# Moving one wait of TensorE and one multiplication from VectorE to GpSimd in a three-block decoder layer

**Profiler page.** One profiled execution on the slowest core, in us unless ns is written; L12 is line 12 of the kernel. 1 busy time (PEld: TensorE's weight loads), 2 busy tenths in 40 slices (PEclk: granted clock), 3 DMA queues, 4 the chain that ended last, 5 costly groups with the idle time before them and its releaser, 6 DMA issues.

```text
span 1596.5 us, 67819 instructions
## 1 busy us (share of the span) xinstructions
PE 1506.4 (94%) x27277; PEld 1194.9 (75%) x27404; DVE 1278.2 (80%) x3337; ACT 947.1 (59%) x2897; POOL 629.7 (39%) x975
## 2 busy tenths in 40 slices
PE   6889999999999999999999999999999999999964
PEld 5677777777777877777787777777777777777742
DVE  6567787788888888888888888888888888888764
ACT  3354656656665665666566566656656665665652
POOL 2233434434434443443444344344444434434431
PEclk8999999999999999999999999999999999999965
DMA  6232433333434333343333334333333433433310
GB/s 206 81 101 84 132 105 101 120 111 100 132 103 118 109 116 109 104 132 103 113 113 113 111 105 132 102 114 113 112 112 105 131 102 106 122 112 112 86 68 27
DMA packets 195143, 174.71 MB, mean 109 GB/s; under 512 B 141887, under 2 KB 143551, under 8 KB 186890
## 3 DMA queue, kind: packets, MB, share of 16 engines
q1 hardware_dynamic: 195082, 173.87, 36.3%
HBM read 139.76 MB, written 34.08 MB: 109 GB/s over the span
## 4 chain that ended last, share of the span: by engine, by line
PE 73%; DVE 18%; issue 5%; ACT 4%; DVEq 0%; POOL 0%; POOLq 0%
PE bank L386 13%; PE bank L387 12%; PE bank L389 12%; PE bank L378 6%; PE quad L440 5%; PE quad L453 5%; PE bank L548 5%; PE quad L500 4%; PE bank L482 4%; PE bank L535 4%; DVE w_sum L950 2%; DVE neg_max L941 2%; DVE ex L946 2%; DVE st L971 2%; ACT Hs L686 2%
## 5 line engine op out<-in xcount | busy, mean ns | idle before, releaser
L679 ACT ACTIVATE Dx<-Mb,a_col 128x128 f32<-128x128 f32 x1024 | 317.7, 388 | 4.1 <-DMA Mb<-m_rows 4.1
L820 POOL TENSOR_TENSOR ex<-ex,w_rec 128x512 f32<-128x512 f32 x64 | 67.1, 1048 | 510.7 <-DVE w_rec L955 510.7
L825 POOL TENSOR_SCALAR_AFFINE_SELECT Dx<-Dx 128x512 f32<-128x512 f32 x256 | 167.5, 679 | 88.4 <-ACT Dx L679 88.4
L1015 DVE SCALAR_TENSOR_TENSOR Dx<-quad,Dx 128x512 f32<-128x512 f32 x256 | 158.7, 681 | 4.4 <-POOL Dx L825 4.1
L721 ACT ACTIVATE ln<-ve 128x1 f32<-128x1 f32 x192 | 38.1, 199 | 197.0 <-DVE ve L976 197.0
L839 POOL TENSOR_TENSOR r<-r,lns_sb 128x512 f32<-128x512 f32 x64 | 82.6, 1290 | 173.2 <-DVE r L1038 106.2
L649 ACT ACTIVATE x1T<-bank 128x512 f32<-128x512 f32 x64 | 38.3, 599 | 149.0 <-PE bank L378 149.0
L386 PE MATMUL bank<-wq_high,x_high 128*128 128x512 f32 x256 | 115.1, 450 | 10.5 <-DVE wq_low L1161 8.5
L386 PE MATMUL bank<-wv_high,x_high 128*128 128x512 f32 x256 | 114.0, 445 | 1.5 <-issue 1.3
L386 PE MATMUL bank<-wk_high,x_high 128*128 128x512 f32 x256 | 114.0, 445 | 0.0
L453 PEld LDWEIGHTS quad<-PT,VG 32*32 32x32 f32 x8192 | 74.9, 103 | 51.9 <-issue 51.2
(11 more groups left out here) (164 smaller groups left out, 4168.5 us busy)
## 6 DMA issues: line engine op xcount, KB each, us to landing
Mb<-m_rows SPq DMA_DIRECT2D x64, 1024.0 KB, 4.7
xb<-in_x SPq DMA_DIRECT2D x256, 64.0 KB
cb<-in_ctx SPq DMA_DIRECT2D x64, 256.0 KB, 2.7
xr<-in_x SPq DMA_DIRECT2D x64, 256.0 KB, 2.7
v_rows<-v_sb SPq DMA_DIRECT2D x64, 256.0 KB, 2.4
VG<-v_rows SPq DMA_DIRECT2D x64, 256.0 KB, 3.9
out_dram<-yo SPq DMA_DIRECT2D x64, 256.0 KB, 2.8
Dx<-in_wq SPq DMA_DIRECT2D x4, 256.0 KB, 3.7
```

Of the source, the lines that this page charges most:

```text
L679: last = go(Dx[t.parity()][:, j, n, :], Mb[t.parity()][:, h, :], ACT.Exp, bias=a_col[t.parity()][:, h:h + 1], scale=-1.0)
L825: nc.gpsimd.affine_select(Dx[t.parity()][:, j], Dx[t.parity()][:, j], compare_op=ALU.is_ge, fill=0.0, base=0, pattern=[[0, CH], [1, P]], c ...
L1015: stt(out=Dx[t.parity()][:, j], in0=quad[:, j, :].rearrange("p (c n) -> p c n", n=P), scalar=float(D) ** -0.5, in1=Dx[t.parity()][:, j], o ...
```

**Timings so far.**

- time, median of 3 runs: 1596.8 us (1593.08 to 1603.48)
- the profiled execution: 1598.22 us, span 1596.5 us
- busy PE / DVE / ACT / POOL: 1506.4 / 1278.2 / 947.1 / 629.7 us (94 / 80 / 59 / 39% of the span)
- PE busy from 600 to 1000 us of the span: 393.9 of 400 us, granted clock 1.00
- experts' output product (L548, PE): 76.0 us busy, 20.3 us idle before it
- `r_y` (L1038, DVE), 400 to 1400 us: 43 times, mean 685 ns
- chain that ended last: PE 73%, DVE 18%, issue 5%, ACT 4%

**Computes.**

```python
# 1: attention over the 16 heads of each token (head dim 32)
x = layernorm(x + attention(x, Wq, bq, Wk, bk, Wv, bv, Wo, bo))
# 2: mLSTM over the 128 rows, queries from x, keys and values from ctx
C = (q @ k.T) / sqrt(32) * exp(log_D - max_log_D)
normalizer = maximum(abs(C.sum(-1)), exp(-max_log_D))
h = C / (normalizer + 1e-6) @ v                      # per head
h = (h - mean(h)) * rsqrt(var(h) + 1e-6) * ln_scale  # per head
x = layernorm(x + h)
# 3: experts: gate, choose one of 8, low-rank update
gate = sigmoid(slope * (score(x) - center)); best = argmax(gate); g = max(gate)
x = layernorm((1 - g) * x + g * (bias[best] + degen[best] @ (update[best].T @ (x - debias[best]))))
```

**Change tried.** PE's wait for the copied sums stands at the head of the attention output and no longer at the experts' output product; it is a wait for the same tile. The multiplication by `h_rs` is made by POOL, in front of its multiplication by `ln_scale`, in the same step; DVE's list no longer has it. The waits of the multiplication stay as they were.

```diff
             def a_O(t):
                 pe.wait_ge(s.pads_set, PADS)
+                pe.wait_ge(s.Hs_sb, upto(t, 2))
                 pe.wait_ge(s.PT_sb, upto(t))
...
             def x_Y(t):
                 pe.wait_ge(s.LT_sb, upto(t))
-                pe.wait_ge(s.Hs_sb, upto(t, -3))
                 edge(pe, t, (s.x2T_sb, -1), (s.KT_sb, -5))
                 mm(bank[6][:], LT[:], degen_sb[:], start=True, stop=True).then_inc(s.Y_ps, 1)
...
+            def r_y(t):                       # on POOL
+                pool.wait_ge(s.hrs_sb, upto(t))
+                pool.wait_ge(s.x2_sb, upto(t, 1))
+                tt(r2[:].rearrange("p (c j d) -> p c j d", j=4, d=D),
+                   Hs[:, :, 0:P].rearrange("p c (j d) -> p c j d", d=D),
+                   h_rs[:].rearrange("p (c j) -> p c j", j=4).unsqueeze(3).broadcast_to([P, CH, 4, D]),
+                   ALU.mult).then_inc(s.y1_sb, 1)
...
                 if c.real():                  # POOL's step
+                    r_y(c)
                     r_y2(c)
...
-            def r_y(t):                       # on DVE, the same operation
...
-                if d.real():                  # DVE's step
-                    r_y(d)
```

More of the change, by code:

```diff
@@ L1033, in r_var @@
                 stt(out=h_ve[:], in0=h_nn[:], scalar=ML_EPS, in1=h_var[:], op0=ALU.mult, op1=ALU.add).then_inc(s.hve_sb, 1)
-            def r_y(t):
[L1036 to L1040, removed]
             def r_stats(t):
```

**Outcome.** The kernel needs nearly the same time, 0.4% less.

The change makes the kernel 0.4% faster: 1592.01 us against 1598.12 us, medians of 20 runs each, ratio 0.996 with a 95% interval of 0.9946 to 0.9973. The profiled execution has a span of 1593.7 us.

What follows compares the result with a forecast made beforehand. The prediction took PE, busy about 98% of every 23.3 us step, to bound the kernel in the steady part. It summed 1596.8 - 17 + 2 to about 1582 us, between 1573 and 1599.

Steps and rivals of the forecast that it cites:

- PE's wait for the copied sums, in front of the experts' output product: Steady part, before the experts' output product: PE's one regular idle stretch; about 0.27 us a step gained, 17 us in 64 steps.
- ACT's column copy: Before the value product: copy ends at 822.37, so PE can load at 822.49, not 822.76; about 0.27 us a step.
- Taking the multiplication off DVE brings nothing: DVE's list: the multiplication costs 0.68 us there, but DVE idles 1.01 us for the projection right behind it; no gain.
- POOL has room for the multiplication: POOL, before its scale: 2.78 us idle, the multiplication takes about 1.3 us; counted as 0 in the steady part.
- The end of the kernel, where the pipeline drains: In the drain each step is a bare chain, so the multiplication on POOL loses 1 to 2 us.
- The strongest way to the other side: POOL's added work holds up the gate's operations, delaying PE's transposes about 0.5 us a step: 1612 us; slower by over 1%: 0.10.

**Why the prediction missed the size.**

**Result and main cause.** The change brought 0.4% where 0.9% was forecast. That its 1592.0 us lie between 1573 and 1599 us is no merit of the sum, as a gain sized nearly right and a loss put at nothing came together. It is two changes of opposite sign: with the wait moved alone the kernel took 1577.4 us against 1596.4 us before (ratio 0.9883), with the multiplication moved alone it took 1611.0 us (ratio 1.0083). The loss comes from one meeting of two engines. With the multiplication on POOL, POOL's addition for the next residual (1.27 us) starts beside the last operation of the first normalisation on DVE. In 22 of 50 steps of the loop DVE's operation then takes 1.6 us instead of 0.55 to 0.9 us, PE waits for what hangs on it, and those steps are 23.53 us long instead of 22.99 us. With that addition put ahead of POOL's three masks, and nothing else altered, that operation never took longer than 1.02 us in the loop, no step longer than 23.06 us, and the whole change took 1578.6 us (ratio 0.9885).

**PE's wait for the copied sums, in front of the experts' output product, was its only regular gap, worth 0.27 us a step or 17 us: right.** Moved alone it gave 19.1 us; the step fell from 23.32 to 23.01 us on average. The product now starts 0.2 us before the copy of the sums ends.

**ACT's column copy, which the value product needs, stops PE at 0.27 us: right in every second step.** With the wait moved alone, the loop's two steps took 23.05 and 22.98 us, 0.27 and 0.34 us less than before. The copy ends 9.31 us after the start of the one step and 9.24 us after that of the other, and in the first the value product's first product with the weights starts 1.31 to 1.33 us after the attention output instead of 1.25 to 1.27 us. The sum had put 0.12 us between the copy's end and PE's load and had read the copy in a step where it ends early. With the whole change the value product starts 0.04 to 0.06 us behind the copy in every step, but in every second one the copy comes 0.07 us later.

**Taking the multiplication off DVE brings nothing: right.** With it on DVE or on POOL, the wait moved and POOL's residual addition out of the way, the times are 1577.4 and 1578.6 us, with intervals that overlap. DVE waited for the projection right behind it (0.7 us a step where the multiplication stays on DVE, 0.5 us where it doesn't and the gate's operation is held up).

**POOL has room for the multiplication, so its price in the steady part is 0: this step failed.** POOL did have idle time (2.78 us before its scale, the multiplication by `ln_scale`), and no operation of POOL came late. But what ended that idle time was DVE's multiplication, the only thing the scale waits for in the kernel. With the multiplication on POOL that wait is gone, and everything behind it on POOL came *earlier*: the scale from 15.1 to 13.1 us after the step's start, the residual addition from 19.8 to 18.3 us in the long steps and 18.4 us in the others. At 18.2 and 18.1 us DVE starts its normalisation's operation. The term put at 0 was 14.6 us alone (1611.0 - 1596.4).

**The end of the kernel, where the pipeline drains, loses 1 to 2 us: not seen.** From the start of the last of DVE's operations of this kind to the end of the span passed 62.5 us before, 62.9 us with the whole change, 61.0 us with the wait alone and 60.0 us with the addition moved as well.

**The strongest way to the other side was small DVE operations held up by POOL, at 1612 us: the kind of mechanism was right, the victim wrong.** The gate's operation with two operands in SBUF did grow from 0.23 to 0.90 us and ended with POOL's scale (806.76 against 806.73). But it stands in front of DVE's wait for the projection, and with it still at 0.90 us every step was at most 23.06 us long. That the multiplication alone took 1611.0 us is no confirmation of the 1612 us: that figure stood for the whole change and came from another operation. The operation that cost time was a large one with one tensor operand and two per-row scalars, which the prediction did not look at, although before it already took 0.90 us beside POOL's masks where its like at another place took 0.54 us with POOL idle.

The Trainium skill, page "SBUF — State Buffer", section "Who interferes with whom", says that GpSimd (POOL) shares a pair of SBUF ports with VectorE (DVE). It says that a VectorE operation in a two-port mode, which `tensor_scalar` can enter, contends for the pair, that one with two SBUF inputs does so against a GpSimd operation that reads SBUF, and that whichever issues first keeps the pair while the other fully blocks. The traces agree that one is held until the other has ended: DVE's operation ended 0.28 us after POOL's addition when it lost (812.14 against 811.86), and the addition took 1.46 instead of 1.28 us when DVE's operation was first. They don't show in which mode DVE's operation ran, and the order of the starts in the records is not the order in which the two were served: each DVE operation of the loop that lost starts 0.04 to 0.13 us *ahead* of the addition.

**What to carry to other kernels.**

- When work is taken away from in front of an engine's list, work out where everything behind it lands, not only whether the engine has room: here the added 1.05 us of work fitted, and what cost time was that the addition behind it came 1.5 us earlier.
- Before moving work to POOL, mark in the timeline the DVE operations that are long beside POOL and short elsewhere, and put POOL's two-operand operations where DVE is not on its way to PE.
- Two edits in one change can hide each other: 0.988 and 1.008 showed as 0.996.

**What the runs showed of the hardware.**

- Who wins is settled by about 0.1 us. In the whole change, DVE's operation was held up in every step of the loop in which POOL's addition started at most 0.13 us after it in the records, and in none in which it started 0.15 us or more after. With the multiplication moved alone, a distance of 0.14 us went either way. The record's start of a held-up DVE operation thus lies before the point at which it gets on.
- What runs on POOL matters: beside masks of about 0.65 us the operation took 0.55 to 1.0 us, beside the 1.28 us addition 1.6 us. The two differ in length and in the number of inputs, and no run here separates the two.
- The long steps are always the same one of the two that the loop holds, and the two are not alike. With the wait moved alone, where it does no harm, DVE's operation starts 18.11 us after the start of the one and 18.18 us after that of the other. With the multiplication moved alone it starts at 18.44 us in both, and it is POOL's addition that differs (18.56 against 18.67 us). Why the addition's place differs was not followed up.
- The multiplication took 1.05 us on POOL with a broadcast operand, 0.24 us less than POOL's scale with two full operands of the same size (1.29 us), and 0.68 us on DVE.
